# Two buffers of gated rows, and the adds of the first 18 tiles moved to the last nodes

### What does this kernel compute?

```python
xn = _layernorm(x, axis=-1)
x = x + _L0_gnn_ref(xn, src, dst, edge_weight, ...) + _L0_mix_ref(xn[None], ...)[0]
x = x + _L0_ffn_ref(_layernorm(x, axis=-1)[None], ...)[0]
...
# in _L0_ffn_ref
top_p, top_idx = jax.lax.top_k(probs, TOP_K)
weights = top_p / top_p.sum(axis=-1, keepdims=True)
h = jax.nn.gelu(jnp.einsum('end,edh->enh', xe, W1) + b1[:, None, :], approximate=False)
y = jnp.einsum('enh,ehd->end', h, W2) + b2[:, None, :]
sel = jnp.take_along_axis(y_tok, top_idx[:, :, None], axis=1)
out = (weights[:, :, None] * sel).sum(axis=1)
```

### What does the change do?

`yg` and the token numbers `tokn` become two buffers used in turn, and ScalarE copies the tokens in place of VectorE (`tokens_next` is gone). The gated rows of tiles 0 to 17 are not added in their turns: SyncE stores them in a table in DRAM (`y_store`) and loads them back into 12 free buffers in turn (`y_back`), the first 6 after node 46, 6 more once rows for the third late tile are requested, and the last 6 during the late tiles. GpSimd adds them in the order `TAIL`: six tiles between the slots of the last nodes and twelve after them, and then tiles 37 to 55. The pad rows are written when the final counts `basei` are there (`s_bases`), before the wait for the list of late tiles.

```diff
+NSTORE = 18
+ADD0 = 48
+TAIL = ([("slots", 45), ("tile", 0), ("tile", 1), ("tile", 35), ("slots", 46), ("tile", 2), ("tile", 3), ("tile", 36), ("slots", 47),
+         ("tile", 4), ("tile", 5), ("slots", 48)] + [("tile", j) for j in range(6, NSTORE)])
...
-    yg = xin[:, :, :].rearrange("p b d -> p (b d)").bitcast(F32)[:, 0:2 * D].rearrange("p (a d) -> p a d", a=2)
+    yg = [xin[:, 2 * b:2 * b + 2, :].rearrange("p b d -> p (b d)").bitcast(F32).rearrange("p (a d) -> p a d", a=2) for b in range(2)]
...
+    back = [view.rearrange("p (a d) -> p a d", a=2)
+            for view in (wkv[:, 0, :, :].rearrange("p c n -> p (c n)").bitcast(F32),
+                         wkv[:, 1, :, :].rearrange("p c n -> p (c n)").bitcast(F32),
+                         ek[:, :, :].rearrange("p a d -> p (a d)"),
+                         xT[:, :, :, :, :].rearrange("p h a c n -> p (h a c n)").bitcast(F32),
+                         v[:, :, :, :].rearrange("p h c n -> p (h c n)")[:, 0:2 * D], srcT[:, 0:2 * D])]
+    back += [acc_flat[:, 9216 + k * 2 * D:9216 + (k + 1) * 2 * D].rearrange("p (a d) -> p a d", a=2) for k in range(6)]
+    NBACK = len(back)
...
+        def y_store(j, b):
+
+            sp.wait_ge(s_yg, j + 2)
+            sp.dma_start(ytab[bass.ds(j * 2 * P, 2 * P), :].rearrange("(a p) d -> p a d", p=P), yg[b]).then_inc(s_ys, 16)
+
+        def y_back(j):
...
+            if j == 0:
+                sp.wait_ge(s_ys, 32 + 16 * NSTORE)
+            if j == 5:
+                sp.wait_ge(s_idx, 2 * EIT + 2)
+            if j == 6:
+                sp.wait_ge(s_sT, NT)
+            if j >= NBACK:
+                sp.wait_ge(s_add, ADD0 + 32 * order[j - NBACK] + 32)
+            sp.dma_start(back[j % NBACK], ytab[j * 2 * P:(j + 1) * 2 * P, :].rearrange("(a p) d -> p a d", p=P)).then_inc(s_yb[j % NBACK], 16)
...
-        with sp.Fori(SEL0 + 2, FULL - 1) as n:
+        with sp.Fori(0, NSTORE // 2) as k:
+            for b in range(2):
+                n = 2 * k + SEL0 + 2 + b
+                node(n, s=n - SEL0, j=n - (SEL0 + 1), store=b)
+        with sp.Fori(SEL0 + 2 + NSTORE, FULL - 2) as n:
             node(n, s=n - SEL0, j=n - (SEL0 + 1))
+        n = FULL - 2
+        node(n, s=n - SEL0, j=n - SEL0 - 1)
+        for j in range(6):
+            y_back(j)
         for n in range(FULL - 1, NT):
             node(n, s=n - SEL0, j=n - SEL0 - 1)
         tile_w2(NSEL - 1)
 
-        sp.wait_ge(s_list, 1)
-        e = tile_w1(NSEL, 1)
+        sp.wait_ge(s_bases, 1)
         for k in range(NEXP):
             r = sp.value_load(basei[0:1, k:k + 1], min_val=0, max_val=ZROW)
             sp.dma_start(slots[bass.ds(r, 2 * P), :].rearrange("(a p) d -> p a d", p=P), padrow[:, :, :]).then_inc(s_pads, 16)
+        sp.wait_ge(s_list, 1)
+        e = tile_w1(NSEL, 1)
         tile_rows(NSEL, 1)
         tile_w2(NSEL, 1, e)
         e = tile_w1(NSEL + 1, 0)
         tile_rows(NSEL + 1, 0)
         tile_w2(NSEL + 1, 0, e)
         tile_rows(NSEL + 2, 1)
+        for j in range(6, NBACK):
+            y_back(j)
 
         for k in range(NPOST):
             s = NSEL + k
@@ -553,6 +607,8 @@
...
+            for j in range(NBACK + 2 * k, min(NBACK + 2 * k + 2, NSTORE)):
+                y_back(j)
...
@@ -646,35 +703,44 @@
         with pool.Fori(0, CTX_IT + 3) as i:
             gathers(i, 0)
...
+
+            if back_:
+                pool.wait_ge(s_yb[j % NBACK], YB0[j % NBACK] + 16 * (j // NBACK) + 16)
...
             else:
-                pool.wait_ge(s_tok, j + 1)
+                pool.wait_ge(s_yg, j + 2)
             pool.wait_ge(s_out, 16 * j + 16 * SEL0 + 16 if not (isinstance(j, int) and j >= NSEL) else 16 * NT + 16)
-            pool.wait_ge(s_add, 32 * j + 16)
+            pool.wait_ge(s_add, 32 * position + ADD0)
...
+        with pool.Fori(CTX_IT + 3, TLAG + NSTORE) as i:
             gathers(i, 0, lambda: scatters(i - (CTX_IT + 3)))
             gathers(i, 1)
-        with pool.Fori(TLAG, EIT) as i:
-            gathers(i, 0, lambda: scatters(i - (CTX_IT + 3)))
-            tile_out(i - TLAG, yg, tokn)
-            gathers(i, 1)
-        for m in range(EIT - CTX_IT - 3, NT):
-            if m - (EIT - CTX_IT - 3) + EIT - TLAG < NKEEP:
-                tile_out(m - (EIT - CTX_IT - 3) + EIT - TLAG, yg)
-            scatters(m)
+        with pool.Fori(0, (EIT - TLAG - NSTORE) // 2) as k:
+            for b in range(2):
+                i = 2 * k + TLAG + NSTORE + b
+                gathers(i, 0, lambda: scatters(i - (CTX_IT + 3)))
+                tile_out(i - TLAG, yg[b], tokn[b], i - TLAG - NSTORE)
+                gathers(i, 1)
+        i = EIT - 1
+        gathers(i, 0, lambda: scatters(i - (CTX_IT + 3)))
+        tile_late(i - TLAG)
+        gathers(i, 1)
+        for what, t in TAIL:
+            if what == "slots":
+                scatters(t)
+            else:
+                tile_late(t)
         for j in range(NKEEP, PAIRS):
-            tile_out(j, late[j - NKEEP])
-        pool.wait_ge(s_add, 32 * PAIRS + 16)
+            tile_late(j)
+        pool.wait_ge(s_add, 32 * PAIRS + ADD0)
...
-        def gated(j, dst_):
+        def gated(j, dst_, stored=True, tok=None):
             act.wait_ge(s_y1, j + 2)
             act.wait_ge(s_gt, j + 2)
             if not (isinstance(j, int) and j >= NKEEP):
-                act.wait_ge(s_add, 32 * j + 16)
+                if stored:
+                    act.wait_ge(s_ys, 16 * j + 16)
+                else:
+                    act.wait_ge(s_ys, 16 * NSTORE + 32)
+                    act.wait_ge(s_add, 32 * (j - NSTORE) + ADD0 - 32)
+                    act.activation(tok, toki[:, bass.ds(j, 1), :].rearrange("p a b -> p (a b)"), ACT.Copy)
             for a in range(2):
                 last = act.activation(dst_[:, a, :], y[:, a, :], ACT.Copy,
                                       scale=gates[:, bass.ds(j, 1), a:a + 1].rearrange("p a b -> p (a b)"))
             last.then_inc(s_yg, 1)
...
+        with act.Fori(0, NSTORE // 2) as k:
+            for b in range(2):
+                n = 2 * k + SEL0 + 2 + b
+                node(n, n - 1, j=n - (SEL0 + 1), b=b)
+        with act.Fori(0, (NKEEP - NSTORE) // 2) as k:
+            for b in range(2):
+                n = 2 * k + SEL0 + 2 + NSTORE + b
+                node(n, n - 1, j=n - (SEL0 + 1), b=b, stored=False)
+        n = SEL0 + 1 + NKEEP
+        node(n, n - 1, j=NKEEP, b=(NKEEP - 1) % 2, stored=False)
+        for n in range(n + 1, NT):
             node(n, n - 1, j=n - SEL0 - 1)
...
-        def tokens_next(j):
-
-            dve.wait_ge(s_add, 32 * j + 16)
-            dve.tensor_copy(tokn[:, :], toki[:, bass.ds(j, 1), :].rearrange("p a b -> p (a b)")).then_inc(s_tok, 1)
...
-                    tokens_next(j - 1)
...
         dve.wait_ge(s_rk, NT)
-        ch.did(dve.tensor_copy(basei[:, :], base[:, :]))
```

More of the change, by code:

```diff
@@ L62, in program @@
     slots = nc.dram_tensor("slots", (NEXP * CAP + 2 * P, ROW), F32, kind="Internal").ap()
+    ytab = nc.dram_tensor("y_table", ((NSTORE + 1) * 2 * P, D), F32, kind="Internal").ap()
     wtab1 = nc.dram_tensor("w1_table", (NEXP * P, 2 * W1N), F16, kind="Internal").ap()
@@ L65, in program @@
     with ExitStack() as part:
-        whole(nc, part, xn_table, xn16_table, slots, wtab1, wtab2, x, src, dst, edge_weight, gnn_W1, gnn_b1,
+        whole(nc, part, xn_table, xn16_table, slots, ytab, wtab1, wtab2, x, src, dst, edge_weight, gnn_W1, gnn_b1,
               gnn_W2, gnn_b2, Wqkv, Wout, gamma, Wr, br, ln_g, ln_b, ffn_W1, ffn_b1, ffn_W2, ffn_b2, out)
@@ L84, in __call__, with whole @@
         self.settle()
-def whole(nc, part, xn_table, xn16_table, slots, wtab1, wtab2, x, src, dst, edge_weight, gnn_W1, gnn_b1,
+def whole(nc, part, xn_table, xn16_table, slots, ytab, wtab1, wtab2, x, src, dst, edge_weight, gnn_W1, gnn_b1,
           gnn_W2, gnn_b2, Wqkv, Wout, gamma, Wr, br, ln_g, ln_b, ffn_W1, ffn_b1, ffn_W2, ffn_b2, out):
@@ L235, in whole @@
     bT = dabT[:, 576:592].rearrange("p (c e) -> p c e", c=KC)
-    tokn = dabT[:, 432:434].bitcast(I32)
+    tokn = [dabT[:, 432 + 2 * b:434 + 2 * b].bitcast(I32) for b in range(2)]
     cur = sb("cur", [P, NEXP])
@@ L258, in whole @@
     late += [view.bitcast(F32).rearrange("p (a d) -> p a d", a=2)
-             for view in (xin[:, 2:4, :].rearrange("p b d -> p (b d)"), hot[0][:, :, :, :].rearrange("p k t w -> p (k t w)"),
+             for view in (xin[:, 0:2, :].rearrange("p b d -> p (b d)"), hot[0][:, :, :, :].rearrange("p k t w -> p (k t w)"),
                           hot[1][:, :, :, :].rearrange("p k t w -> p (k t w)"))]
+    back = [view.rearrange("p (a d) -> p a d", a=2)
[6 more added lines that the diff above has]
+    NBACK = len(back)
     psE = [banks[0], banks[1]]
@@ L355, in whole @@
     s_gr = sem("s_gr")
-    s_front, s_back, s_router = sem("s_front"), sem("s_back"), sem("s_router")
+    s_front, s_rear, s_router = sem("s_front"), sem("s_rear"), sem("s_router")
     s_lnT, s_lnc = sem("s_lnT"), sem("s_lnc")
@@ L364, in whole @@
```

(58 more changed lines are left out.)

### Where does the old version spend its time?

One profiled execution on the slowest core, in us unless ns is written; L12 is line 12 of the kernel. 1 busy time (PEld: TensorE's weight loads), 2 busy tenths in 40 slices (PEclk: granted clock), 3 DMA queues, 4 the chain that ended last, 5 costly groups with the idle time before them and its releaser, 6 DMA issues. The chain is left out here.

```text
span 1867.5 us, 43728 instructions
## 1 busy us (share of the span) xinstructions
PE 1445.0 (77%) x13365; PEld 1208.3 (65%) x13365; DVE 1244.5 (67%) x4130; ACT 804.7 (43%) x1694; POOL 1169.4 (63%) x1078
## 2 busy tenths in 40 slices
PE   2449967777787878778787787877778778859996
PEld 1226746666676667667676666766667667647995
DVE  6965556777786668666786767866668666644442
ACT  1424423433344445444454444544445444535663
POOL 1435677777767777777777777777777776121232
PEclk9969976767678888787797877977888787889998
DMA  6654437778566576565765657656576666467884
GB/s 215 207 169 142 141 106 255 253 251 289 190 201 200 171 212 189 176 201 170 211 196 170 207 166 207 191 174 199 170 211 189 174 205 168 125 180 232 259 251 122
DMA packets 167867, 361.51 MB, mean 194 GB/s; under 512 B 25648, under 2 KB 119274, under 8 KB 151430
## 3 DMA queue, kind: packets, MB, share of 16 engines
q1 hardware_dynamic: 102772, 220.81, 36.0%
q0 software_dynamic: 61296, 137.20, 27.1%
q10 hardware_dynamic: 3746, 2.83, 0.5%
HBM read 294.42 MB, written 66.32 MB: 193 GB/s over the span
## 5 line engine op out<-in xcount | busy, mean ns | idle before, releaser
L630 POOL DMA_INDIRECT got<-xn_table,idx x832 | 854.1, 1027 | 334.5 <-issue 234.9
L1512 PE MATMUL bank<-arena,stage 128*128 128x256 f16 x1968 | 290.0, 306 | 0.3 <-ACT arena L793 0.3
L1512 PEld LDWEIGHTS bank<-arena,stage 128*128 128x128 f16 x1968 | 220.0, 113 | 61.0 <-issue 11.2
L1512 PE MATMUL bank<-stage,arena 128*128 128x256 f16 x1968 | 223.4, 274 | 7.0 <-DMA stage<-w_table 7.0
L1512 PE MATMUL bank<-hot,got 128*128 128x64 f16 x4992 | 185.7, 198 | 43.6 <-DMA got<-xn_table,idx 38.1
L1512 PEld LDWEIGHTS bank<-hot,got 128*128 128x128 f16 x4992 | 176.6, 102 | 59.1 <-DMA got<-xn_table,idx 44.5
L1512 PEld LDWEIGHTS bank<-stage,arena 128*128 128x128 f16 x1968 | 190.9, 98 | 29.9 <-issue 7.2
L641 POOL DMA_INDIRECT slots<-row,slot x98 | 103.3, 1054 | 102.2 <-DVEq L1295 78.8
L793 ACT ACTIVATE arena<-bank,dabT 128x256 f32<-128x256 f32 x328 | 133.6, 472 | 56.5 <-PE bank L1512 55.8
L660 POOL DMA_INDIRECT out_dram<-xin,dabT x76 | 123.8, 1629 | 44.3 <-issue 22.2
L1104 DVE TENSOR_TENSOR hot<-mask,wT 128x512 f16<-128x512 f16 x210 | 144.1, 690 | 1.0
(11 more groups left out here) (287 smaller groups left out, 3020.1 us busy)
## 6 DMA issues: line engine op xcount, KB each, us to landing
stage<-w_table SPq DMA_DIRECT2D x96, 1024.0 KB, 6.8
stage<-in_L_ffn_W_dram SPq DMA_DIRECT2D x16, 1024.0 KB, 11.6
w_table<-arena SPq DMA_DIRECT2D x16, 1024.0 KB
arena<-w_table SPq DMA_DIRECT2D x16, 1024.0 KB, 5.7
arena<-slots SPq DMA_DIRECT2D x56, 260.0 KB, 3.4
got<-xn_table,idx POOLq DMA_INDIRECT x832
arena<-in_L_ffn_b_dram SPq DMA_DIRECT2D x56, 128.0 KB, 6.1
acc<-in_x_dram SPq DMA_DIRECT2D x6, 1024.0 KB, 16.0
```

Of the source, the lines that this page charges most:

```text
L630: pool.indirect_dma_start(out=got[h][:, k, :], out_offset=None, in_=xn16_table[:, :], in_offset=bass.IndirectOffsetOnAxis(ap=idx[h][:, k:k ...
L1512: return pe.matmul(o, lhsT, rhs, start=start, stop=stop, **kw)
```

### How fast was the old version?

| | us |
|---|---|
| time, median of 3 runs (1866.31 to 1871.85) | 1868.8 |
| time of the profiled execution | 1869.27 |
| its span | 1867.5 |
| GpSimd busy | 1169.4 (63%) |
| TensorE busy | 1445.0 (77%) |
| VectorE busy | 1244.5 (67%) |
| 832 gathers (L630), mean of one | 1.027 |
| 98 scatters to the slots (L641), mean of one | 1.054 |
| 76 adds from `xin` (L660), mean of one | 1.629 |

### What was predicted before the run?

GpSimd's queue and the wait behind it were taken to set the loop's pace, with adds tile after tile in the tail: 1868.8 - 74 (loop) + 67 (tail) = 1862 us, range 1836 to 1884 us.

### Faster or slower?

New time over old: 1.0069, so slower.

The changed kernel takes 1880.8 us, median of 6 runs (1877.5 to 1887.0), beside 1869.4 us for the kernel before (1865.9 to 1871.9): ratio 1.0069, 95% interval 1.0048 to 1.0090. It is slower by 0.7%. The profiled execution took 1881.3 us, its span is 1879.5 us against 1867.5 us.

What follows compares the result with a forecast made beforehand.

Steps and rivals of the forecast that it cites:

- the sign: Whole kernel: faster, 1862 us from 1868.8; chances 0.50 faster, 0.20 within 0.3%, 0.30 slower.
- a gain of 74 us in the turns of the loop: Node loop: 47 us from 18 turns without adds plus 27 us from 17 turns with the second buffer.
- a cost of 67 us in the tail: Tail: the last add begins near 1930 instead of 1855 us, 75 us, taken as 67.
- Turns without adds: Node loop: 18 turns without adds of tile rows take 26.5 us instead of 29.1 us, a gain of 47 us.
- Turns with the second buffer: Node loop: in 17 turns the wait goes and GpSimd's own work, about 27.5 us, remains; a gain of 27 us.
- Under the weight loads a tile costs 8 to 10 us: Last stage: an add lands after 7.9 us under the weight loads, so a tile costs 8 to 10 us; 9 used.
- 14 tiles until the loads end: Tail: of 12 + 19 tiles from about 1700 us, GpSimd adds about 14 at 9 us each to 1826 us.
- The 8 us taken off: Tail: the cost of 75 us was lowered to 67 us in case loads interfere less.
- The case I had named as the strongest on the other side: Last stage: every add lands as late as 8.5 us, a tile costs 10.7 us, the tail 88 us; 1883 us.
- The wait for the loads back: Tail: twelve tiles load only behind the first late tile's transposes, at 1691 us, so GpSimd idles until about 1700 us.
- The six tiles between the last nodes: Between the last nodes: six returned tiles fit there, with no cost counted.
- The pad rows, taken as nothing: Pad rows wait for SyncE in the same place as before; counted as nothing.

### Why the prediction had the sign wrong

Forecast was 1862 us: a gain of 74 us in the turns of the loop against a cost of 67 us in the tail, which is what follows them. Measured was 1880.8 us. The time lies within the range given (1836 to 1884 us), on the other side of the time before.

**The main cause.** The adds of tile rows are one chain: a tile's two adds start only when those of the tile before have landed. The change puts 12 of the 18 moved tiles at the front of that chain when the nodes are done, before the 19 late tiles. While the weights of the last stage are loaded, a tile of the chain takes about 11 us, as long as one of TensorE's tiles (10.9 us), so the chain does not catch up. TensorE finishes 80.7 us earlier than before (1770.8 against 1851.5 us), but 17 tiles are still to be added when the loads end, just before that, and the kernel ends 108.7 us behind TensorE, against 16.0 us before. With the adds of those 12 tiles left out and all else in place the kernel took 1787.1 us, ratio 0.9574 to the kernel before, where the changed kernel has 1.0069: the adds, with GpSimd's wait for their rows, cost 0.0495 x 1869 = 93 us.

**Turns without adds: right, and too small.** I took 26.5 us for a turn without adds, from one turn before the adds began; the turn before that one took 25.7 us in the same trace. In the changed kernel it is (1027.27 - 562.70) / 18 = 25.8 us, so against the 29.1 us before 18 turns gain 60 us and not 47.

**Turns with the second buffer: right.** I took 27.5 us, GpSimd's own work (the sum that I wrote as 27.9 us is 27.8). It is (1466.14 - 1027.27) / 16 = 27.4 us. With both buffers and no tile stored, the turns took 27.4 us on average and the kernel 1804.4 us. Together the loop gained 85.5 us where I had 74.

**"Under the weight loads a tile costs 8 to 10 us": this is the step that failed.** I took 9 us a tile, 14 tiles until the loads end and 17 at 6.5 us after it. The 14 tiles took from 1612.8 to 1763.6 us, 10.8 us each and not 9, which is 25 us more; the 12 at the front took 11.1 us each. The 17 took 6.6 us each, as I had it. The rows I had read give this price: the median landing of 7.9 us, with the 1.9 us between the two issues and some 0.7 us from a landing to the next issue, comes to 10.5 us. I shaded it down without a row that shows it. Adds out of step with the loads did not land faster: the median is 8.3 us under the loads, against the 7.9 us I had read, and 3.8 us only when the loads are over.

That 14 tiles came out right was luck. I had the loads end 25 us before TensorE does; in both kernels the last weight load is issued only 16 us before TensorE's end (at 1835.8 and 1754.9 us). So the stretch under loads was 151 us and not 126, and at 10.8 us a tile it held as many tiles as I had counted at 9 us in the shorter one.

**The 8 us taken off: wrong too.** My own sum gave 75 us, and I took 67 in case the loads interfered less. No row stood behind that.

**The sum.** From TensorE's end to the kernel's end it took 108.7 us against 16.0 us before: 92.7 us more. Within 1 us that is my 67, the 25 us of the price and the 8 us taken off, less the 6 us by which the twelve tiles started earlier than I had them (158 us before TensorE's end and not 151). Another 4.8 us were lost from the scatter of the last turn to TensorE's end (304.6 us against 299.8 us before), so the tail cost 97.5 us. The loop gave 11 us more than forecast, the tail cost 30 us more. The case I had named as the strongest on the other side, 10.7 us a tile and 1883 us, is close to the one that came.

The Trainium skill, page "DMA: Bandwidth & Descriptors", section "Queues, rings and completion order", says that each DMA engine takes turns between the queues it has work for, packet by packet. The trace agrees in direction: the same adds land after 3.8 us at a DMA share of 0.36 and after 8.3 us at 0.85. Turns packet by packet no view here shows, and no run took the loads away to test them as the cause.

**The wait for the loads back: right, with a row misread.** I had GpSimd idle until tiles 6 to 11 are loaded back behind the first late tile's transposes. It idled 34.8 us. But the transposes that I placed at 1691 us in the kernel before are those of the second late tile; those of the first are at 1681.0 us. In the changed kernel they are at 1599.0 us, and the loads back begin at 1602.9 us. With those loads issued earlier the kernel took 1854.8 us, ratio 0.9960: the idle time was worth 1% of the kernel, and even without it the 18 stored tiles cost more than they gain (1804.4 us with none stored).

**The six tiles between the last nodes: wrong.** I took them to cost nothing. With only these six stored the kernel took 1804.5 us, no less than the 1804.4 us with none: 11.2 us gained in the loop, 8.7 us lost behind it. GpSimd's scatters stood in order behind adds whose rows were not yet loaded back: the slots of node tile 46 were ready at 1527.8 us and were scattered at 1544.6 us. In the changed kernel about 10 us go this way (304.6 us from the scatter of the last turn to TensorE's end, 294.4 us with none stored), little beside the chain.

**The pad rows, taken as nothing: open.** They are written from 1582.2 us, and SyncE came to them only behind the same wait for the last tile beside the nodes, as I had said. They were not tested alone. With no tile stored and the early pad rows in place, the stretch from the last turn to TensorE's end is 5.4 us shorter than before (294.4 against 299.8 us); whether the pad rows give any of that is not shown.

**The size of each half.** The change without the stored tiles, that is the two buffers with the early pad rows, is worth 3.3% (1804.4 us). Storing a tile gains 27.4 - 25.8 = 1.6 us in its turn and costs about 6.6 us at the end once the chain of adds outlasts TensorE.

### What carries over to other kernels?

Before work is taken off a busy queue and put later, add up the serial chain it joins: here 31 tiles of 6.6 to 11.1 us, against about 160 us of TensorE's work in the last stage. Price each link by the time measured in the stretch where it will run, with the loads that run there, not by the unloaded one or by a guess between. Then compare it with the time in which the other engine makes one more: at 11 us against 10.9 us a backlog stays as it is, at 9 us it would have shrunk by almost 2 us a tile. A second buffer that removes a wait and adds no work can be had by itself; try it alone first.

### What did the runs show of the hardware?

- The same indirect add of 128 rows lands 3.8 us after its issue when little else moves (3.7 to 3.9) and 8.3 us (up to 10.1) beside the weight loads; the issue on GpSimd is 1.55 us in both. The Trainium skill, page "DMA: Bandwidth & Descriptors", section "SWDGE vs HWDGE vs iDMA", says that an accumulate during a DMA is to be had from GpSimd only; no run here tried it elsewhere.
- With adds in the turns the landing was slow too, but harmless with two buffers: a median of 7.8 us in the changed kernel, and ScalarE waited 3.2 us in all. In the kernel before the median there was 4.6 us; why it rose is not shown.
- Whether tiles could be added without waiting for each other was not tried: two tiles can hold rows of the same node.
